# Cross-attention and expert FFN on one core: key rows moved straight from the parts, x normalised by chunk, value and query products among the first maxima

## The chip, the cores and the metric

One core of a Trainium2 chip runs the whole program. The metric is the time of one execution on the device, in microseconds (us), given as the median of several runs.

## The reference, cut to what matters

```python
h = layernorm(x)                       # x: 2048 tokens x 256
q, k, v = h @ wq + bq, ctx @ wk + bk, ctx @ wv + bv      # ctx: 1601 keys x 256
score = einsum('bhqd,bhkd->bhqk', q, k) / sqrt(16)       # 16 heads of 16
x = x + (softmax(score) @ v) @ wo + bo
h = layernorm(x); e = argmax(mean(h) @ Wr + br)          # one of 8 experts
x = x + relu(h @ W1[e] + b1[e]) @ W2[e] + b2[e]
```

## The kernel before, in words

The 2048 tokens are four chunks of 512 (NC), the 16 heads four groups of four (NG), and a chunk's work on a group is a unit. A group has two pairs of heads; the two heads of a pair lie in the two halves of the partitions (from 0 and from 64), so that two score products run at once.

Queries and keys are split into a high and a low part in a rounded format (f32r), and a product of the two is the sum of three terms, `TERMS_Q = "hlh"` against `TERMS_K = "hhl"`. So each head's 16 rows become 48 rows of `kpack` and `qbuf` (both in `r_kq`), and two further rows hold ones against the negated maxima.

The order of the work ahead of the groups is written out by hand in `PRE` (lines 327 to 337): turns of the context (`ctx_t`) and of x (`x_t`), products of keys (`k`, halves b=0 and b=1 of the heads), values (`v`, 13 tiles) and queries (`q`). PE makes each (`before`, L1131: the lines 1127, 1151, 1157 and 1168), ACT takes it out of PSUM (L748 to L772) and writes the high part, DVE or POOL subtract for the low part (L900, L665, L679), and POOL adds the bias of the values (L673). The first `GAP` of `PRE` stand ahead of the first maximum; the rest, from query product (0, 1) on, stand among the first maxima as `steps`.

The rows of `kpack` come by way of HBM: SP stores the two parts, the high one twice (`store_k`, L489), into `k_terms`, waits until they have landed, and loads 48 rows at a time (`load_k`, L497). Queries go the same way (`store_q` L506, `load_q` L514).

DVE normalises x (statistics in `layer_stats`, L905 and L908; chunks 1 to 3 at L925 and L928) before the first maximum.

Then come the maxima. `ITEMS` is the list of items: a quarter of the keys against a tile of 128 tokens for one pair of heads (`max_scores`, L1193, two products side by side), of which DVE reduces both halves at once (`take_max`, L953). 32 such items make a unit, then a "turn" brings the negated maxima into rows. PE begins item n when DVE has taken item n-2. `NFIRST` = 48 items go ahead of the groups, each followed by its share of `steps` or, where it has none, by `KEEP_FIRST[1]` fillers (`keep_first`, L1303: products that nobody reads). `KEEP_FIRST[0]` fillers stand ahead of the first item. After them each group follows a written order of scores (L1211), maxima and products with the values (L1231).

Of the kernel before, what the change touches and what calls it, by code (L numbers as in the profile page):

```python
# [5 lines left out]
def cross_attention_then_expert_ffn(  # L6
# [104 lines left out]
    POOL_SPLITS = [0, 2]  # L111


    STATS_AT = (13, 14, 20)
    LN_AT = 8
# [4 lines left out]
    KEEP_FIRST = (24, 2)  # L120

    ctx = ExitStack()
    with ctx:
# [11 lines left out]
        def sem(name):  # L135
            return ctx.enter_context(nc.semaphore(name))
# [57 lines left out]
        sel = sb("sel", [H, CB, P])  # L194
# [15 lines left out]
        eps_sb = sb("eps_sb", [P, 1])  # L210
        den_flat = sb("den_flat", [P, H * QC // P])
# [15 lines left out]
        k_dram = nc.dram_tensor("k_terms", (C, NT, KEYS), fp32, kind="Internal").ap()  # L227
# [15 lines left out]
        x_s = [sem(f"x_loaded{n}") for n in range(NC)]  # L243
        small_s = sem("small_loaded")
# [3 lines left out]
        sel_s = sem("selection_half_ready")  # L248
        fills_s = sem("fills_ready")
        v_s = sem("v_biased")  # L250
        krows_s = sem("rows_of_ones_ready")
# [11 lines left out]
        kstored_s = [sem(f"k_stored{g}") for g in range(NG)]  # L263
# [186 lines left out]

        @block.sync
        def _(sp):
# [25 lines left out]
            for n in range(1, NC):  # L478
                load_x(n)
            sp.dma_start(wo_sb[:, :, :], wo_in.rearrange("(b p) n -> p b n", p=P)).then_inc(wo_s, 16)  # L480

            def runs(terms):

                return [("hl".index(p), terms.index(p), terms.count(p)) for p in "hl"]

            def store_k(b, part, rows, stored):

                _, t, count = runs(TERMS_K)[part]
                sp.dma_start(k_dram[b * P + rows.start:b * P + rows.stop, t:t + count, :],  # L489
                             k_part[rows, part:part + 1, b, :].bitcast(fp32).broadcast_to(  # L490
                                 [rows.stop - rows.start, count, KEYS])).then_inc(stored, 16)

            def load_k(g):

                src = k_dram[g * HG * D:(g + 1) * HG * D, :, :].rearrange("(j a d) t k -> a (d t) j k", j=GP, a=2)
                for a in range(2):
                    sp.dma_start(kpack[HALF * a:HALF * a + KR, g * GP:(g + 1) * GP, :].bitcast(fp32),  # L497
                                 src[a]).then_inc(left_s[g], 16)
# [42 lines left out]
            for b in range(CB):  # L541
                groups = range(b * HB // HG, (b + 1) * HB // HG)
                if b == 0:
                    store_q(0, b)

                sp.wait_ge(high_s, STAGED.index(("k", len(KN) - 1, b)) + 1)
                half = [slice(k * HG * D, (k + 1) * HG * D) for k in range(len(groups))]
                store_k(b, 0, half[0], kstored_s[groups[0]])
                for n in range(len(KN)):
                    wait_split(sp, STAGED.index(("k", n, b)))  # L550
                store_k(b, 1, half[0], kstored_s[groups[0]])
                store_k(b, 0, half[1], kstored_s[groups[1]])
                sp.wait_ge(kstored_s[groups[0]], 32)
                if b == 0:

                    sp.wait_ge(krows_s, 32)
                load_k(groups[0])
                if b == 0:
                    sp.wait_ge(qout_s[0], 32)
                    load_q(groups[0], 0)  # L560
                store_k(b, 1, half[1], kstored_s[groups[1]])
                sp.wait_ge(kstored_s[groups[1]], 32)
                load_k(groups[1])
                if b == 0:
                    load_q(groups[1], 0)
            store_q(0, 1)
            sp.wait_ge(qout_s[0], CB * 32)
            for g in range(HB // HG, NG):
                load_q(g, 0)

# [57 lines left out]
        def _(pool):  # L628
            pool.memset(ident[:, :], 0.0).then_inc(ident_s, 1)
# [5 lines left out]
            pool.memset(sel[:, :, :], 1.0).then_inc(ident_s, 1)  # L635
            for b in range(CB):

                s_b = sel[:, b, :]
                pool.wait_ge(ident_s, 5 + b)
                pool.affine_select(out=s_b, in_=s_b, compare_op=ALU.is_ge, fill=0.0, base=D * b * HB,  # L640
                                   pattern=[[1, P]], channel_multiplier=-D).then_inc(sel_s, 1)
                pool.wait_ge(sel_s, b + 1)
                pool.affine_select(out=s_b, in_=s_b, compare_op=ALU.is_ge, fill=0.0, base=D - 1 - D * b * HB,
                                   pattern=[[-1, P]], channel_multiplier=D).then_inc(ident_s, 1)
# [6 lines left out]
            for a in range(2):  # L651
                ones = slice(HALF * a + KR, HALF * a + ROWS)
                pool.dma_start(kpack[ones, 1:NP, :].bitcast(fp32),
                               kpack[ones, 0:1, :].bitcast(fp32).broadcast_to([ROWS - KR, NP - 1, KEYS])
                               ).then_inc(krows_s, 16)
            pool.memset(v_all[:, :, :], 1.0).then_inc(fills_s, 1)
            pool.wait_ge(fills_s, 4)
            for i in BY_POOL[:BY_POOL.index(SHARED)]:
                kind, n, b = STAGED[i]
                o, w = span(kind, n)  # L660
# [7 lines left out]
            pool.wait_ge(small_s, 80)  # L668
            for n in range(KT):
                rows = P if n < KT - 1 else KLAST  # L670
                v = v_all[0:rows, n, 0:H * VW].rearrange("p (h w) -> p h w", w=VW)[:, :, 0:D]
                wait_taken(pool, pre_at("v", n, 0))
                pool.tensor_tensor(v, v, b_row[0:rows, :].rearrange("p (h d) -> p h d", h=H), ALU.add).then_inc(v_s, 1)  # L673
            for i in range(SHARED, len(STAGED)):
                kind, n, b = STAGED[i]
                o, w = span(kind, n)
                cols = slice(o, o + w)
                pool.wait_ge(high_s, i + 1)
                pool.tensor_tensor(q_part[:, 1, b, cols], stage[:, i % STAGES, :],  # L679
                                   q_part[:, 0, b, cols].bitcast(fp32), ALU.subtract).then_inc(parts_p, 1)  # L680
# [782 lines left out]
```

## Time and profile before

| what | value |
|---|---|
| median of 3 runs | 757.66 us (756.89 to 759.18) |
| the profiled execution | 758.89 us, of which its span 756.8 us |
| PE busy | 739.0 us, 98% of the span |
| DVE, ACT, POOL busy | 591.2, 538.0, 83.6 us |
| DMA | 39.30 MB |
| granted TensorE clock, mean | 0.998 |

The span is the time from the first to the last instruction. The chain of waits gives PE 93% of it. A group of 33 us repeats 16 times from 103 us on; the work that the diff touches lies ahead of that.

### The profile page before, as it was taken

To read this page: it belongs to the slowest core of one execution; us is meant where nothing else is said; L and a number is where in the kernel's file an instruction comes from. 1 tells how busy PE (TensorE), PEld (TensorE's weight loads), DVE (VectorE), ACT (ScalarE), POOL (GpSimd) and SP (SyncE) were. 2 spreads that over 40 slices of the span, in tenths; PEclk is the share of its full clock that TensorE was granted. 3 is DMA by queue.
4 is the path that set the end of the run, shared out by engine and by line. 5 is a ranking of instruction groups with operands and counts; after the bars stand their busy time and mean duration, and the time that the engine had idled before them with its cause. 6 is when DMAs were issued, how large, how long until landed. Compare 5 with 4: busy or idle time off the path is not lost.

```text
span 756.8 us, 14867 instructions
## 1 busy us (share of the span) xinstructions
PE 739.0 (98%) x6074; PEld 397.1 (52%) x6074; DVE 591.2 (78%) x789; ACT 538.0 (71%) x1000; POOL 83.6 (11%) x111
## 2 busy tenths in 40 slices
PE   5999999999999999999999999999999998999998
PEld 4754444444444444444444444444444444779988
DVE  2758889999999999999999999999997136754341
ACT  3612278888898888988888888888889865383450
POOL 5421214100000021000002100000210000062000
PEclk9999999999999999999999999999999999999999
DMA  9888780000101010010101001010100000030011
GB/s 234 212 164 227 192 299 10 23 23 8 31 2 32 22 40 23 8 31 2 32 23 39 25 6 31 2 32 2 39 6 4 10 1 9 14 105 1 29 36 49
DMA packets 23907, 39.30 MB, mean 52 GB/s; under 512 B 4731, under 2 KB 13764, under 8 KB 23840
## 3 DMA queue, kind: packets, MB, share of 16 engines
q1 hardware_dynamic: 21022, 33.97, 17.0%
q0 software_dynamic: 1792, 4.18, 1.9%
q8 instruction: 48, 0.79, 0.4%
q10 hardware_dynamic: 1026, 0.21, 0.2%
q14 instruction: 19, 0.16, 0.1%
HBM read 22.27 MB, written 13.50 MB: 47 GB/s over the span
## 4 chain that ended last, share of the span: by engine, by line
PE 93%; DVE 3%; DMA 2%; ACT 1%; issue 0%; SPq 0%; DVEq 0%; ACTq 0%
PE ps L1231 29%; PE ps L1211 22%; PE ps L1193 17%; PE ps L1303 3%; PE ps L1168 2%; PE ps L1268 2%; PE ps L1422 2%; PE ps L1420 2%; PE ps L1421 2%; PE ps L1400 2%; PE ps L1401 2%; PE ps L1405 2%; PE ps L1151 2%; PE ps L1157 1%; PE ps L1127 1%; DVE part_max L953 1%
## 5 line engine op out<-in xcount | busy, mean ns | idle before, releaser
L953 DVE TENSOR_REDUCE part_max<-ps 128x2 f32<-128x804 f32 x512 | 482.9, 990 | 38.2 <-PE ps L1193 30.5
L806 ACT ACTIVATE r_p<-ps 128x512 f32<-128x512 f32 (+1 forms) x832 | 441.7, 596 | 83.7 <-PE ps L1211 66.5
L1231 PE MATMUL ps<-r_p,v_all 128*32 128x256 f32 (+2 forms) x3200 | 252.8, 399 | 0.7 <-ACT r_c L786 0.3
L1211 PE MATMUL ps<-r_kq 50*128 50x512 f32 (+1 forms) x832 | 229.0, 458 | 1.7 <-ACT r_p L806 1.6
L1193 PE MATMUL ps<-r_kq 48*128 48x402 f32 x1024 | 217.9, 397 | 0.8 <-DVE part_max L953 0.8
L1211 PEld LDWEIGHTS ps<-r_kq 50*128 50x128 f32 (+1 forms) x832 | 107.4, 180 | 118.9 <-ACT r_p L806 91.2
L1193 PEld LDWEIGHTS ps<-r_kq 48*128 48x128 f32 x1024 | 99.5, 184 | 81.8 <-issue 44.7
L1231 PEld LDWEIGHTS ps<-r_p,v_all 128*32 128x32 f32 (+1 forms) x3200 | 68.0, 108 | 102.1 <-issue 66.0
L1095 DVE TENSOR_TENSOR hid<-r_c,hid 128x512 fp32r<-128x512 f32 x32 | 24.7, 780 | 35.9 <-ACT hid L852 35.7
L865 ACT ACTIVATE r_c<-ps,b_sb 128x512 f32<-128x512 f32 x32 | 21.9, 687 | 27.2 <-PE ps L1405 24.6
L1422 PE MATMUL ps<-w_high,hid 128*128 128x256 f32 x128 | 36.0, 281 | 0.0
L1421 PE MATMUL ps<-w_low,hid 128*128 128x256 f32 x128 | 36.0, 281 | 0.0
L1420 PE MATMUL ps<-w_high,hid 128*128 128x256 f32 x128 | 36.0, 281 | 0.0
L1059 DVE TENSOR_TENSOR xs<-ps,xs 128x256 f32<-128x256 f32 x16 | 6.8, 424 | 36.5 <-PE ps L1268 36.5
L767 ACT ACTIVATE r_p<-ps,bq_sb 128x512 f32<-128x512 f32 x8 | 5.5, 687 | 39.5 <-PE ps L1168 39.5
L696 POOL DMA_DIRECT2D den_flat<-denominators x3 | 1.8, 587 | 264.6 <-DMA r_c<-r_c 264.6
L718 POOL TENSOR_TENSOR xs<-xs,b_row 128x256 f32<-128x256 f32 x16 | 17.2, 1117 | 113.1 <-DMA b_row<-in_L_ffn_b 113.1
L1303 PE MATMUL ps<-k_part 128*128 128x512 f32 x84 | 27.7, 432 | 0.0
L1400 PE MATMUL ps<-x_high,w_high 128*128 128x512 f32 x64 | 25.3, 396 | 1.4 <-ACT w_high L843 1.4
L1401 PE MATMUL ps<-x_low,w_high 128*128 128x512 f32 x64 | 25.4, 396 | 0.0
L1420 PEld LDWEIGHTS ps<-w_high,hid 128*128 128x128 f32 x128 | 24.1, 188 | 0.1
L1421 PEld LDWEIGHTS ps<-w_low,hid 128*128 128x128 f32 x128 | 24.1, 188 | 0.1
(117 smaller groups left out, 467.2 us busy)
## 6 DMA issues: line engine op xcount, KB each, us to landing
r_kq<-q_terms SPq DMA_DIRECT2D x32, 192.0 KB, 3.6
r_kq<-k_terms SPq DMA_DIRECT2D x8, 600.4 KB
q_terms<-q_part SPq DMA_DIRECT2D x8, 512.0 KB, 4.5
k_terms<-k_part SPq DMA_DIRECT2D x4, 800.5 KB, 11.0
xs<-in_x SPq DMA_DIRECT2D x4, 512.0 KB, 12.0
q_terms<-q_part SPq DMA_DIRECT2D x8, 256.0 KB, 4.6
xs<-in_x POOLq DMA_DIRECT2D x1, 2048.0 KB, 12.2
out_x<-xs SPq DMA_DIRECT2D x16, 128.0 KB, 1.7
```

The source lines that it names most:

```text
L806: act.activation(probs[0:rows, s % PR, j, :], ps[0:rows, e % NE, :], ACT.Exp, scale=SCALE).then_inc(prob_s, 1)
L953: dve.reduce_max(part_max[:, unit % 2, :, j, t, quarter], ps[:, bank:bank + 2, 0:MW], AX.X).then_inc(max_s, 1)
L1095: dve.tensor_tensor(hid[:, 1, c % 2, f, :], hid_raw[:, i % 4, :], hid[:, 0, c % 2, f, :].bitcast(fp32), ALU.subtract).then_inc(hid_low_s, 1)
L1193: last = pe.matmul(ps[:, bank + a, 0:MW], qbuf[half, g * GP + j, t * P:(t + 1) * P], kpack[half, g * GP + j, o:o + MW], start=True, stop=True)
L1211: pe.matmul(ps[0:rows, e % NE, :], kpack[half, pair, kt * P:kt * P + rows], qbuf[half, pair, :], start=True, stop=True).then_inc(score_s, 1)
L1231: last = pe.matmul(ps[j * COL:(j + 1) * COL, V_BANK, cols], v, probs[0:rows, s % PR, j, cols], start=(kt == 0), stop=(kt == KT - 1 and par ...
L1303: pe.matmul(ps[:, V_BANK, :], k_part[:, 0, 0, 0:P], k_part[:, 0, 0, 0:QC], start=True, stop=True)
L1400: pe.matmul(ps[:, i % 4, :], w1_high[:, b, rows], x_high[:, b, cols], start=(b == 0), stop=False)
L1401: pe.matmul(ps[:, i % 4, :], w1_high[:, b, rows], x_low[:, c, b, :], start=False, stop=False)
L1420: pe.matmul(y, h, w2_high[:, f, :], start=(f == 0), stop=False)
L1421: pe.matmul(y, h, w2_low[:, f, :], start=False, stop=False)
L1422: last = pe.matmul(y, l, w2_high[:, f, :], start=False, stop=(f == FT - 1))
```

## The change

The rows of `kpack` no longer go through HBM. Each move (`move_k`, `move_q`) takes one head's 16 rows of one part straight to every third of the 48 rows of one term: 12 moves a group. For group 0 SP moves the first heads of both pairs and POOL the second heads, pair 0 ahead of pair 1, with their query rows (`first_rows`); SP moves groups 1 to 3. PE waits by pair (`first_s`, `first_p`). The queries of the other groups and chunks still go through HBM.

x's chunks 1 to 3 are loaded by POOL after these moves. DVE takes a chunk's statistics after maxima 4, 12 and 16, and its offset (minus mean times the reciprocal) after 7, 15 and 21; ACT takes the three roots and normalises (`NORMAL_AFTER`). Two value products stay ahead of the first maximum; eleven go among the first maxima, each in two halves (kb 0 and 1), as the query products do, one step after each of the first 42 items. Fillers: 4 ahead of the first maximum in place of 24, and after the last six items alone. POOL splits keys 0 and the four of the second half of the heads, DVE the rest.

```diff
-    POOL_SPLITS = [0, 2]
-    STATS_AT = (13, 14, 20)
-    LN_AT = 8
+    POOL_SPLITS = [0, 5, 6, 7, 8]
+    V_EARLY = 2
+    BETWEEN = ["v 2", "q 0 1", "v 3", "v 4", "v 5", "v 6", "x_t 1", "v 7", "q 1 0", "v 8", "q 1 1", "x_t 2", "v 9",
+               "q 2 0", "v 10", "q 2 1", "x_t 3", "v 11", "q 3 0", "v 12", "q 3 1"]
+    ONES_AFTER = ("v", 6, 0)
+    STATS_ITEMS = {4: 1, 12: 2, 16: 3}
+    OFFSET_ITEMS = {7: 1, 15: 2, 21: 3}
+    ROOT_AFTER = {("v", 3, 0): 1, ("x_t", 1, 1): 2, ("v", 8, 0): 3}
+    NORMAL_AFTER = {("v", 5, 0): 1, ("q", 1, 0): 2, ("x_t", 2, 1): 3}
-    KEEP_FIRST = (24, 2)
+    KEEP_FIRST = (4, 2)
...
+        K_MOVES = 2 * GP * NT
+        def move_q(eng, j, a, p, landed):
+            rows = slice((2 * j + a) * D, (2 * j + a + 1) * D)
+            for t in [t for t in range(NT) if TERMS_Q[t] == p]:
+                eng.dma_start(qbuf[HALF * a + t:HALF * a + KR:NT, j, :].bitcast(fp32),
+                              q_part[rows, "hl".index(p), 0, 0:QC].bitcast(fp32)).then_inc(landed, 16)
+        def move_k(eng, g, j, a, p, landed):
+            b, r = divmod(g * HG + 2 * j + a, HB)
+            for t in [t for t in range(NT) if TERMS_K[t] == p]:
+                eng.dma_start(kpack[HALF * a + t:HALF * a + KR:NT, g * GP + j, :].bitcast(fp32),
+                              k_part[r * D:(r + 1) * D, "hl".index(p), b, :].bitcast(fp32)).then_inc(landed, 16)
+        def first_rows(eng, j, halves, landed):
+            eng.wait_ge(high_s, STAGED.index(("q", 0, 0)) + 1)
+            for a in halves:
+                move_q(eng, j, a, "h", landed)
+            wait_split(eng, STAGED.index(("q", 0, 0)))
+            for a in halves:
+                move_q(eng, j, a, "l", landed)
+            eng.wait_ge(fills_s, 3)
+            for p in "hl":
+                wait_k(eng, 0, p)
+                for a in halves:
+                    move_k(eng, 0, j, a, p, landed)
...
+            for j in range(GP):
+                first_rows(sp, j, [0], first_s[j])
+            store_q(0, 0)
+            for g in range(1, NG):
+                for p in "hl":
+                    wait_k(sp, g * HG // HB, p)
+                    for j in range(GP):
+                        for a in range(2):
+                            move_k(sp, g, j, a, p, left_s[g])
...
+                if i == BY_POOL[1]:
+                    for j in range(GP):
+                        first_rows(pool, j, [1], first_p[j])
+                    load_x(1)
+                    pool.dma_start(b_row[:, :], bv_in.partition_broadcast(P)).then_inc(bv_s, 16)
...
+                if i == BY_POOL[3]:
+                    load_x(2)
+                    load_x(3)
...
+                if n in STATS_ITEMS:
+                    c = STATS_ITEMS[n]
+                    dve.wait_ge(x_s[c], 16)
+                    layer_stats(range(c * TQ, (c + 1) * TQ))
+                if n in OFFSET_ITEMS:
...
+                    dve.wait_ge(sqrt_s, c + 1)
+                    dve.reciprocal(rstd[:, t0:t1], sd[:, t0:t1]).then_inc(rstd_s, 1)
+                    dve.wait_ge(rstd_s, c + 1)
+                    dve.scalar_tensor_tensor(off_x[:, t0 - TQ:t1 - TQ], mv[:, t0:t1, 0], -1.0, rstd[:, t0:t1],
+                                             ALU.mult, ALU.mult).then_inc(off_s0, 1)
...
+                if unit == 0 and (t, quarter) == (0, 0):
+                    pe.wait_ge(first_s[j], 2 * NT * 16)
+                    pe.wait_ge(first_p[j], 2 * NT * 16)
...
-                keep_first(KEEP_FIRST[1] if made == upto else 0)
+                keep_first(KEEP_FIRST[1] if made == len(steps) else 0)
```

PE's order from the last key products to the third maximum, before (L1157 value products, L1127 turns of x, L1303 fillers, L1193 a maximum's pair, L1168 half a query product):

```order
L1151 MATMUL ps<-r_p 128x400 x6
L1157 MATMUL ps<-r_p 128x256 x24
L1157 MATMUL ps<-r_p 65x256 x2
L1127 MATMUL ps<-ident,xs 128x128 x8
L1303 MATMUL ps<-k_part 128x512 x24
L1193 MATMUL ps<-r_kq 128x402 x2
L1303 MATMUL ps<-k_part 128x512 x2
```

And now (L1189 keys, L1195 values, L1348 fillers, L1238 a maximum's pair, L1209 half a query product):

```order
L1189 MATMUL ps<-r_p 128x400 x6
L1195 MATMUL ps<-r_p 128x256 x4
L1348 MATMUL ps<-k_part 128x512 x4
L1238 MATMUL ps<-r_kq 128x402 x2
L1195 MATMUL ps<-r_p 128x256
L1238 MATMUL ps<-r_kq 128x402 x2
L1209 MATMUL ps<-xn_t,r_p 128x512
```

Of 26 value matmuls 22 have moved behind the first maximum, one after each pair, with the turns of chunk 1; 20 of the 24 fillers are gone.

SP's order from the last load of weights, before (L506 and L489 stores to HBM, L497 and L514 loads):

```order
L477 DMA r_p<-in_L_xattn_wv 128x2x256
L456 DMA xs<-in_x 128x4x256 x3
L480 DMA wo_sb<-in_L_xattn_wo 128x2x256
L506 DMA q_terms<-q_part 128x2x512
L506 DMA q_terms<-q_part 128x512
L489 DMA k_terms<-k_part 64x2x1601
L489 DMA k_terms<-k_part 64x1601
L497 DMA r_kq<-k_terms 48x2x1601 x2
L514 DMA r_kq<-q_terms 48x2x512 x2
```

And now (L468 and L475 the moves of query and key rows):

```order
L524 DMA r_p<-in_L_xattn_wv 128x2x256
L468 DMA r_kq<-q_part 16x512 x3
L475 DMA r_kq<-k_part 16x1601 x3
L532 DMA q_terms<-q_part 128x2x512
L475 DMA r_kq<-k_part 16x1601 x12
L540 DMA r_kq<-q_terms 48x2x512 x2
L475 DMA r_kq<-k_part 16x1601 x24
```

The rows of the first pairs stand first (the two rows of three come twice, once for each pair), without a store and a load; x and the output weights are gone from this place.

DVE's order from its subtractions on, now (L938 subtractions, L979 a maximum, L943 and L946 statistics, L1017 and L1019 reciprocal and offset); before, all statistics and the normalising stood ahead of the first maximum:

```order
L938 TENSOR_TENSOR k_part<-r_p,k_part 128x400 x2
L979 TENSOR_REDUCE part_max<-ps 128x2 x5
L943 BN_STATS st<-xs 128x6 x4
L946 BN_AGGR mv<-st 128x2 x4
L979 TENSOR_REDUCE part_max<-ps 128x2 x3
L1017 RECIPROCAL rstd<-sd 128x4
L1019 SCALAR_TENSOR_TENSOR off_x<-mv,rstd 128x4
```

Chunk 1's statistics have moved behind five maxima and its offset behind three more; those of chunks 2 and 3 follow in the same way.

## Rows read from the trace of the kernel before

**Rows 1.** Chain of waits, 28 to 104 us: start us, us, what.
```profile
28.80 11.27 PE ps L1157 x52
40.06 0.88 PE ps L1127 x8
40.94 5.59 PE ps L1303 x24
...
59.94 0.59 PE ps L1127 x4
...
102.15 1.01 DVE part_max L953
```

**Rows 2.** Timeline of SP: start us, us, line and transfer, count.
```profile
32.87 2.48 SPq L497 DMA_DIRECT2D r_kq<-k_terms  x2
...
235.70 2.45 SPq L538 DMA_DIRECT2D r_c<-r_c  x4
```

**Rows 3.** Waits of SP's queue, 0 to 120 us: total, times, longest us.
```profile
SPq L497 <- DMA k_terms<-k_part: 33.2, 4, 11.0
```

**Rows 4.** Timeline of PE, first maxima: start us, us, operation.
```profile
46.46 0.45 PE L1193 MATMUL ps<-r_kq 48*128 48x402 f32 x2
...
47.50 0.45 PE L1193 MATMUL ps<-r_kq 48*128 48x402 f32 x2
...
48.54 0.45 PE L1193 MATMUL ps<-r_kq 48*128 48x402 f32 x2
...
49.98 0.45 PE L1193 MATMUL ps<-r_kq 48*128 48x402 f32 x2
```

**Rows 5.** Timeline of DVE, 12 to 75 us.
```profile
12.96 0.17 DVE L917 RECIPROCAL rstd<-sd 128x4 f32<-128x4 f32 x1
...
23.31 0.58 DVE L900 TENSOR_TENSOR k_part<-r_p,k_part 128x400 fp32r<-128x400 f32 x1 [0.76 <-ACT k_part L772]
...
30.52 1.40 DVE L905 BATCH_NORM_STATS2 st<-xs 128x6 f32<-128x256 f32 x4
31.96 0.38 DVE L908 BATCH_NORM_AGGREGATE mv<-st 128x2 f32<-128x6 f32 x4
...
58.94 7.09 DVE L953 TENSOR_REDUCE part_max<-ps 128x2 f32<-128x804 f32 x7 [0.44 <-PE ps L1193]
...
71.41 3.08 DVE L953 TENSOR_REDUCE part_max<-ps 128x2 f32<-128x804 f32 x3 [0.43 <-PE ps L1193]
```

**Rows 6.** Timeline of ACT, 21 to 31 us.
```profile
21.49 0.63 ACT L772 ACTIVATE q_part<-r_p 128x512 fp32r<-128x512 f32 x1
...
24.09 0.54 ACT L772 ACTIVATE k_part<-r_p 128x400 fp32r<-128x400 f32 x1
...
30.57 0.39 ACT L757 ACTIVATE v_all<-ps 128x256 f32<-128x256 f32 x1 [0.30 <-PE ps L1157]
```

**Rows 7.** Timeline of POOL, its own transfers.
```profile
240.06 0.56 POOL L696 DMA_DIRECT2D den_flat<-denominators  x1 [104.37 <-DMA r_c<-r_c]
...
268.42 4.04 POOL L703 DMA_DIRECT2D rec_rows<-reciprocals  x8 [1.46 <-DMA reciprocals<-den_flat]
```

**Rows 8.** DMA issues of the span: count, KB each, median us to landing.
```profile
xs<-in_x SPq DMA_DIRECT2D x4, 512.0 KB, 12.0
...
rec_rows<-reciprocals POOLq DMA_DIRECT2D x24, 64.0 KB, 2.8
```

**Rows 9.** Windows: stretch, us, busy PE, PEld, DVE, ACT, POOL; clock, DMA share, GB/s.
```profile
46.50:72.00 25.50, 25.50 (x95) 10.87 (x94) 21.47 (x22) 5.15 (x8) 3.80 (x3) 1.00 0.93 209
...
624.00:628.00 4.00, 2.36 (x19) 0.96 (x12) 0.56 (x2) 3.89 (x7) 0.00 (x0) 0.93 0.00 0
628.00:631.00 3.00, 3.00 (x14) 1.22 (x13) 1.03 (x3) 0.55 (x2) 0.00 (x0) 0.53 0.00 0
```

**Rows 10.** Timeline of PE, the same product of attention and output weights twice.
```profile
622.32 1.13 PE L1268 MATMUL ps<-wo_sb,r_c 128*128 128x256 f32 x4
...
627.56 2.08 PE L1268 MATMUL ps<-wo_sb,r_c 128*128 128x256 f32 x4
```

More of the change, by code:

```diff
@@ L247, in cross_attention_then_expert_ffn @@
         ident_s = sem("ident_ready")
-        sel_s = sem("selection_half_ready")
         fills_s = sem("fills_ready")
         v_s = sem("v_biased")
+        first_s = [sem(f"pair{j}_first_half_moved") for j in range(GP)]
+        first_p = [sem(f"pair{j}_second_half_moved") for j in range(GP)]
+        off_s0 = sem("offsets_ready")
+        xn_a = sem("xn_ready_act")
         krows_s = sem("rows_of_ones_ready")
@@ L477, in _ @@
             sp.dma_start(w_qkv[:, 2, :, :], wv_in.rearrange("(b p) n -> p b n", p=P)).then_inc(wv_s, 16)
[L478 to L498, printed above, removed]
             def store_q(n, b):
@@ L539, in move_att @@
                                  att_raw[j * COL:j * COL + D, g, :]).then_inc(left_s[g], 16)
[L541 to L558, printed above, removed]
-                    sp.wait_ge(qout_s[0], 32)
[L560 to L565, printed above, removed]
+            for j in range(GP):
[7 more added lines that the diff above has]
+                            move_k(sp, g, j, a, p, left_s[g])
+                if g == 1:
+                    sp.wait_ge(qout_s[0], 32)
+                    load_q(g, 0)
+            for j in range(GP):
+                sp.wait_ge(first_s[j], 2 * NT * 16)
+                sp.wait_ge(first_p[j], 2 * NT * 16)
+            sp.sem_inc(left_s[0], K_MOVES * 16)
+            sp.sem_inc(q_s[0], 32)
             store_q(0, 1)
@@ L650, in _ @@
             pool.wait_ge(fills_s, 3)
[L651 to L655, printed above, removed]
             pool.memset(v_all[:, :, :], 1.0).then_inc(fills_s, 1)
@@ L666, in _ @@
                                    ALU.subtract).then_inc(parts_p, 1)
[L668 to L680, printed above, removed]
+            for i in range(NEED, len(PRE)):
+                kind, n, b = PRE[i]
+                if kind == "v":
+                    rows = P if n < KT - 1 else KLAST
+                    v = v_all[0:rows, n, 0:H * VW].rearrange("p (h w) -> p h w", w=VW)[:, :, 0:D]
+                    pool.wait_ge(bv_s, 16)
+                    wait_taken(pool, i)
+                    pool.tensor_tensor(v, v, b_row[0:rows, :].rearrange("p (h d) -> p h d", h=H), ALU.add).then_inc(v_s, 1)
+                elif kind == "q":
+                    s = STAGED.index(PRE[i])
+                    o, w = span(kind, n)
+                    cols = slice(o, o + w)
+                    pool.wait_ge(high_s, s + 1)
+                    pool.tensor_tensor(q_part[:, 1, b, cols], stage[:, s % STAGES, :],
+                                       q_part[:, 0, b, cols].bitcast(fp32), ALU.subtract).then_inc(parts_p, 1)
+                if PRE[i] == ONES_AFTER:
+                    for a in range(2):
+                        ones = slice(HALF * a + KR, HALF * a + ROWS)
+                        pool.dma_start(kpack[ones, 1:NP, :].bitcast(fp32),
+                                       kpack[ones, 0:1, :].bitcast(fp32).broadcast_to([ROWS - KR, NP - 1, KEYS])
+                                       ).then_inc(krows_s, 16)
             pool.wait_ge(pre_s, len(PRE))
+            pool.wait_ge(rows_s[0], 64)
             pool.dma_start(xs[:, :, :], x_in[0].rearrange("(t p) c -> p t c", p=P)).then_inc(xr_s, 16)
@@ L770, in _ @@
                         act.wait_ge(qout_s[n - QR], CB * 32)
+                        for j in range(GP if n == QR else 0):
+                            act.wait_ge(first_s[j], 2 * NT * 16)
+                            act.wait_ge(first_p[j], 2 * NT * 16)
                     act.wait_ge(pre_a, taken_before(i, True))
@@ L1155, in before @@
                     rows = P if n < KT - 1 else KLAST
-                    for kb in range(CB):
+                    for kb in range(CB) if part is None else [part]:
                         last = pe.matmul(ps[0:rows, bank, 0:C], ctx_t[:, kb, n * P:n * P + rows],
```

95 lines of the change are left out of this document (49 added, 46 removed).

## The prediction

> **What bounds the kernel now.** I read the page first (PE is busy 98% of the span), then the chain of waits, then each engine's timeline from 20 to 104 us, because the diff touches nothing behind that. Up to 103 us the chain lies on PE almost alone [rows 1]: key products until 28.80, 11.27 us of value products (26 matmuls in 52 records, 0.43 us each), 0.88 us of turns of x, and 5.59 us of 24 filler matmuls (0.233 us each), whose product nobody reads. Only then, at 46.46, does the first maximum begin. The fillers stand where PE would otherwise wait for group 0's rows: SP issues the loads of group 0 at 32.87, after its stores to HBM have landed [rows 2], and its queue spends 33.2 us in four such waits [rows 3].
>
> From 46.46 to 103.16 run the 48 first maxima. Their pace is PE's: 1.04 us from one pair of score matmuls to the next where two fillers stand between them, 1.44 us where half a query product does [rows 4]. DVE's reduction alone would take 7.09 / 7 = 1.013 us [rows 5]. So the stretch ahead of the first maximum is bound by PE's order and by the route of the rows through HBM, and the stretch of the first maxima by PE at a pace hardly above DVE's.
>
> **The change part by part.** *Ahead of the first maximum.* Out of PE's order there go eleven value products (22 matmuls, 9.5 us), the turns of chunk 1 (0.88 us) and 20 fillers (4.7 us). Key products end at 28.80 as before; two value products follow, 1.73 us, to 30.53. PE then waits until ACT has taken the second of them (its bank belongs to the maxima): 30.57 + 0.39 = 30.96 [rows 6]. Four fillers make 31.9. That is when PE can begin, if the rows are there.
>
> *Are pair 0's rows there?* Each half is six moves, 3 of queries (16 rows of 2 KB) and 3 of keys (16 rows of 6.4 KB), one half issued by SP, the other by POOL. The high part of the queries is ready at 21.49 + 0.63 = 22.12, of the last keys at 24.09 + 0.54 = 24.63 [rows 6], and the low part one subtraction of DVE later (0.58 [rows 5], about 25.3). Moves of this kind, 16 rows from SBUF to SBUF, are the outputs' rows in the trace: four take SP 2.45 us to issue, 0.61 us each, from 235.70 [rows 2], and POOL, which waits for them, goes on at 240.06 [rows 7], 1.9 us after the last was issued. POOL issues eight 16-row moves in 4.04 us, 0.51 us each [rows 7], and each lands 2.8 us after its issue [rows 8], so they overlap. By these rows POOL's last move for pair 0 is issued at about 25.9 and lands by 28.7, SP's by 28.5; three times the bytes per row adds perhaps 1 us. I take 29.7, that is 2.2 us ahead of PE, and a cost of nothing; the cover is the two value products and the fillers, and without them the wait would begin at 29.
>
> The Trainium skill speaks against these moves: its page "DMA: Bandwidth & Descriptors", section "Rules for kernel authors", has many small transfers gathered into one large one, since under 64 KB most of the time is overhead, and its "Anatomy of one DMA" gives about 2.0 us and the bytes by 436 GB/s for each. Six moves of a half one after another would by that be an estimated 12.9 us, rows at about 35 and a total of about 750.5. The trace's moves overlap, so I keep my sum.
>
> *The first maxima.* One step of the order now follows each of the first 42, half a value product, half a query product or four turns. A value half takes the place of two fillers (0.47 us) and costs 0.43: PE's pace there is 1.00, under DVE's 1.013. A query half keeps PE at 1.44; four turns take 0.59 [rows 1], a pace of 0.97. But DVE now does the statistics of three chunks in this stretch: 1.40 + 0.38 = 1.78 us each, and for each a reciprocal of 0.17 [rows 5], a product of the same size and two hand-overs, 0.45 us. Before, these lay under PE's value products, where DVE was free.
> - Items 0 to 21 are DVE's: 22 x 1.013 = 22.3; three statistics 5.3; three offsets 1.3; and 0.8 where two query halves come early, after items 2 and 3, and PE is the later one. Sum 29.7.
> - Items 22 to 47 are as before: there from 71.41 + 1.03 = 72.4 [rows 5] to 103.16, that is 30.7. Then, 7 query halves, 2 turns and 11 filler items stood in items 22 to 41 (23.5 us); now 8 query halves at 1.44 and 12 others at 1.013 (23.7). So 30.9. The last six keep their fillers.
> - The first reduction starts 0.5 us after PE begins, 32.4. End: 32.4 + 29.7 + 30.9 = 93.0 in place of 103.16: **10.2 us earlier**, though the stretch itself is 4 us longer.
>
> *x by chunk.* Chunks 1 to 3 leave SP's queue for POOL's, behind POOL's twelve moves: 25.9 + 6 x 0.51 = 28.9, so chunk 1 is issued at about 29.5. DVE asks for it after item 4, at 32.4 + 5 x 1.013 + 0.8 = 38.3. The nearest rows are 2.8 us and 12.0 us to landing [rows 8]; the 12.0 are of loads in a queue that still held the contexts. At 29.5 the engines carry only the moves of pair 1 and group 1, so I take 6 us, 35.5, and no cost; the upper bound gives 41.5, a cost of 3.2. While DVE waits there, its reductions, and two items later PE, wait too. ACT's normalising, 12 activations of the size of its 0.39 us [rows 6], and its three roots are 5.6 us over the whole stretch, and ACT was busy there for 5.15 us in 25.5 [rows 9].
>
> *The other queues.* Past its moves for pair 0 and 1, SP issues 36 key moves at 0.61 us, some 22 us, and 11 more transfers, and is done near 60. Group 1 is needed at item 32, near 74, group 2 at item 64. SP's next wait, for item 35, comes later than that. POOL's four splits of the second key half follow its loads and end near 36; they gate only group 2. The ones' rows, x's reload and the output weights have tens of us. Removing those loads from the first 20 us may let the second context tile land earlier: between 0 and 0.5 us, and I take 0.
>
> **The sum.** The profiled execution took 758.9 us; minus 10.2 is 748.7. The median of the runs shown is 1.2 lower than that execution, 757.7, so the figure for a median is **747.5**. Behind 103 us nothing changes, and PE, busy throughout, carries the shift to the end.
>
> **The rivals.**
> - *The moves don't overlap.* If each POOL move took its 2.8 us alone, six from 22.1 would land at 38.9, 7.0 later than PE can begin: 754.5. For it: the keys' moves are larger than any of the kind in the trace. Against it: eight moves issued in 4.04 us, each 2.8 to its landing [rows 7, 8]. The Trainium skill's rule above is this mechanism at a smaller price.
> - *Chunk 1 is late*, by the 12.0 us row: 3.2 more, 750.7. For it: SP's key moves share the engines.
> - *PE's clock drops in the new pauses.* PE may be two items ahead of DVE, so each statistics of 1.78 us leaves it idle for up to that. From 624 to 628 PE was idle 1.64 of 4 us, and over the next 3 us the granted clock was 0.53 (half speed, 1.2 in place of 2.4 GHz); four matmuls took 2.08 in place of 1.13 us [rows 9, 10]. One such drop at up to 1.5 us gives 749.0, three 752.0. Against it: DVE's pace hides a part of each.
> - *Slower: chunk 1 starved.* If the x load gets through only in the gaps of SP's key moves, it lands when those end, near 54; DVE stands from 38.3 to 54, 15.7 us: 763.2. It turns the sign from a landing at 48.5 (38.3 + 10.2). Against it: SP issues 102 KB each 0.61 us, 168 GB/s, and from 46.5 to 72 the same queue moved 209 [rows 9].
>
> **How the numbers follow.** Forecast 0.54, moves apart 0.07, chunk 1 late 0.14, clock 0.18, starved 0.04, the rest 0.03 for waits I don't see. The range goes down by the lighter start (0.5), by the 0.8 of the early query halves if DVE's lag hides them, and by the spread of the runs (0.8): 745.4. Up it takes in a late chunk and the clock drops: 753.0. About 0.3% is what a measurement of this kernel can tell from no change; moves apart, the late chunk and the clock still are faster by more, so faster 0.91, same 0.04, slower 0.05.
>
> **What would show it.** Right: the first maximum between 31.5 and 32.5; no wait of PE for a move of rows; DVE busy in one piece from there to item 21, with three statistics among the reductions; the first value product of the groups near 93.5. Wrong: PE idle ahead of the first maximum (moves), DVE idle ahead of its second statistics (chunk 1), a granted clock under 1.00 between 30 and 95, or a group's start that waits for anything but PE.

## The result, and the profile after

The changed kernel takes 755.08 us (median of 15 runs, 750.39 to 757.54), the kernel before, beside it on the same chip, 758.85 (15 runs, 756.81 to 762.68). The ratio is 0.9947, 95% interval [0.9931, 0.9962]: faster by 0.5%, 3.8 us, where 10.2 us were forecast. The profiled execution took 754.86 us, its span is 753.1 (756.8 before) and its mean granted clock 0.982 (0.998 before). One clock matters for all that follows: TensorE's granted clock, which is 1.00 (2.4 GHz) or 0.50 (1.2 GHz); the times of one kernel differ from run to run in large part by how long it is 0.50. A change from 1.00 to 0.50 is called a fall below. A median is of all runs, a ratio of the fast runs of both kernels (those within 1.5% of the fastest of their kernel), so it can differ from the quotient of the medians.

The timeline of PE in the changed kernel (start us, us, operation; in brackets the idle time ahead of it):

```profile
26.76 1.89 PE L1195 MATMUL ps<-r_p 128*128 128x256 f32 x8
29.43 1.16 PE L1348 MATMUL ps<-k_part 128*128 128x512 f32 x4 [0.78 <-ACT v_all L791]
30.52 0.45 PE L1238 MATMUL ps<-r_kq 48*128 48x402 f32 x2
...
36.80 0.70 PE L1195 MATMUL ps<-r_p 128*128 128x256 f32 x2
...
40.84 0.45 PE L1238 MATMUL ps<-r_kq 48*128 48x402 f32 x2 [2.34 <-DVE part_max L979]
41.22 1.22 PE L1195 MATMUL ps<-r_p 128*128 128x256 f32 x2
42.37 0.70 PE L1238 MATMUL ps<-r_kq 48*128 48x402 f32 x2
...
59.69 2.07 PE L1209 MATMUL ps<-xn_t,r_p 128*128 128x512 f32 x2
61.69 0.45 PE L1238 MATMUL ps<-r_kq 48*128 48x402 f32 x2
```

Its first maximum begins at 30.52 in place of 46.46 [rows 4], and PE waits for no row ahead of it, only 0.78 us for ACT. Then, at 38.50, PE stands for 2.34 us, and from the second instruction behind it on everything takes longer, 1.6 to 1.7 times by these rows: half a value product 1.22 in place of 0.70, a pair of maxima 0.70 in place of 0.45. The timeline of DVE and the chain of waits say what PE stood for, the windows say what came of it:

```profile
31.02 3.01 DVE L979 TENSOR_REDUCE part_max<-ps 128x2 f32<-128x804 f32 x3 [7.66 <-PE ps L1238]
...
35.90 1.00 DVE L979 TENSOR_REDUCE part_max<-ps 128x2 f32<-128x804 f32 x1 [0.43 <-PE ps L1238]
38.09 1.41 DVE L943 BATCH_NORM_STATS2 st<-xs 128x6 f32<-128x256 f32 x4 [1.19 <-DMA xs<-in_x]
39.53 0.38 DVE L946 BATCH_NORM_AGGREGATE mv<-st 128x2 f32<-128x6 f32 x4
...
67.07 4.95 DVE L979 TENSOR_REDUCE part_max<-ps 128x2 f32<-128x804 f32 x5 [0.16 <-PE ps L1238]
```

The chain of waits (start us, us, what):

```profile
27.77 10.30 DMA xs<-in_x
...
38.09 1.42 DVE st L943 x4
...
39.91 0.89 DVE part_max L979
...
40.84 0.45 PE ps L1238 x2
```

Windows (stretch, us, busy PE, PEld, DVE, ACT, POOL; granted clock, DMA share, GB/s):

```profile
36.00:41.00 5.00, 2.66 (x12) 1.21 (x11) 3.77 (x11) 1.52 (x4) 2.39 (x4) 1.00 1.01 333
41.00:61.50 20.50, 20.50 (x48) 8.84 (x48) 15.13 (x32) 4.89 (x11) 5.34 (x8) 0.50 0.81 168
61.50:98.00 36.50, 36.45 (x140) 15.70 (x139) 29.74 (x36) 21.66 (x40) 12.70 (x13) 1.00 0.68 198
...
621.50:628.00 6.50, 6.50 (x26) 3.00 (x27) 1.03 (x3) 2.46 (x5) 0.00 (x0) 0.50 0.00 0
```

POOL issued chunk 1 of x at 27.77, it landed 10.30 us later; DVE, done with item 4 at 36.90, waited 1.19 us for it and then did 1.8 us of statistics. PE, which may be two items ahead, stood. The clock records give the low level from 41.15 to 61.63, 20.48 us in which PE is listed as busy without a gap. In the kernel before it was busy without a gap from 46.5 to 72 as well, at 1.00 [rows 9]. The first value product of the groups, with which the first maxima are over, came at 98.11 (103.59 before), by PE's timelines, now and before:

```profile
98.11 1.07 PE L1276 MATMUL ps<-r_p,v_all 128*32 128x512 f32 x8
```

```profile
103.59 1.06 PE L1231 MATMUL ps<-r_p,v_all 128*32 128x512 f32 x8
```

So 5.5 of the forecast 10.2 us were left there, and 1.8 more went behind it, 1.5 of them at the last group: a pause of PE of 1.65 us, which stood in the kernel before too (1.64), was followed by 6.83 us at half clock, not by the 3.41 of the kernel before [rows 9]. The same product begins 5.08 us earlier than before ahead of that pause (617.24 for 622.32 [rows 10]) and 3.54 us earlier behind it (641.68 for 645.22). PE's timeline there, now and then before:

```profile
617.24 1.13 PE L1313 MATMUL ps<-wo_sb,r_c 128*128 128x256 f32 x4
...
621.45 0.79 PE L1256 MATMUL ps<-r_kq 50*128 50x512 f32 x1 [1.65 <-ACT r_p L844]
...
641.68 1.10 PE L1313 MATMUL ps<-wo_sb,r_c 128*128 128x256 f32 x4 [0.30 <-DVE r_c L1091]
```

```profile
645.22 1.10 PE L1268 MATMUL ps<-wo_sb,r_c 128*128 128x256 f32 x4 [0.30 <-DVE r_c L1053]
```

### The profile page after: what moved, and what is told of

It reads as the page before. It is cut to its first block, busy times and chain, and to the rows that moved or that the text cites. A ratio compares the mean times of both kernels' runs of the same rounds, so it can differ in the third digit from the quotient of the medians.

```text
span 753.1 us, 14808 instructions
## 1 busy us (share of the span) xinstructions
PE 733.6 (97%) x6006; PEld 387.6 (51%) x6006; DVE 582.6 (77%) x779; ACT 544.8 (72%) x1014; POOL 92.1 (12%) x125
## 4 chain that ended last, share of the span: by engine, by line
PE 90%; DVE 3%; DMA 3%; ACT 1%; issue 1%; POOL 0%; SPq 0%; POOLq 0%; DVEq 0%; ACTq 0%
PE ps L1276 29%; PE ps L1256 22%; PE ps L1238 17%; PE ps L1313 2%; PE ps L1209 2%; PE ps L1469 2%; PE ps L1468 2%; PE ps L1467 2%; PE ps L1447 2%; PE ps L1448 2%; PE ps L1452 2%; PE ps L1195 2%; PE ps L1165 2%; DMA xs<-in_x 1%; DVE part_max L979 1%; DMA r_p<-in_ctx 1%
## 5 line engine op out<-in xcount | busy, mean ns | idle before, releaser
L979 DVE TENSOR_REDUCE part_max<-ps 128x2 f32<-128x804 f32 x512 | 482.6, 991 | 43.7 <-PE ps L1238 36.8
L1238 PE MATMUL ps<-r_kq 48*128 48x402 f32 x1024 | 220.7, 401 | 3.2 <-DVE part_max L979 3.1
L1238 PEld LDWEIGHTS ps<-r_kq 48*128 48x128 f32 x1024 | 100.6, 186 | 87.6 <-issue 41.8
L1133 DVE TENSOR_TENSOR hid<-r_c,hid 128x512 fp32r<-128x512 f32 x32 | 25.1, 793 | 35.5 <-ACT hid L890 35.2
L1467 PEld LDWEIGHTS ps<-w_high,hid 128*128 128x128 f32 x128 | 24.1, 188 | 0.1
L1469 PEld LDWEIGHTS ps<-w_high,hid 128*128 128x128 f32 x128 | 24.1, 188 | 0.0
L1195 PE MATMUL ps<-r_p 128*128 128x256 f32 (+1 forms) x52 | 20.8, 497 | 0.0
```

What stands on the lines that cost most here:

```text
L979: dve.reduce_max(part_max[:, unit % 2, :, j, t, quarter], ps[:, bank:bank + 2, 0:MW], AX.X).then_inc(max_s, 1)
L1133: dve.tensor_tensor(hid[:, 1, c % 2, f, :], hid_raw[:, i % 4, :], hid[:, 0, c % 2, f, :].bitcast(fp32), ALU.subtract).then_inc(hid_low_s, 1)
L1195: last = pe.matmul(ps[0:rows, bank, 0:C], ctx_t[:, kb, n * P:n * P + rows], w_qkv[:, 2, kb, :], start=(kb == 0), stop=(kb == CB - 1))
L1238: last = pe.matmul(ps[:, bank + a, 0:MW], qbuf[half, g * GP + j, t * P:(t + 1) * P], kpack[half, g * GP + j, o:o + MW], start=True, stop=True)
L1467: pe.matmul(y, h, w2_high[:, f, :], start=(f == 0), stop=False)
L1469: last = pe.matmul(y, l, w2_high[:, f, :], start=False, stop=(f == FT - 1))
```

## The experiments

The theory: PE's pause at item 4 brings the clock down, the work behind it does not bring it back soon, and this costs what is missing. All kernels but one are edits of the changed kernel; ratios are to the kernel before, with 95% intervals.

**x for chunk 1 early, by SP.**

```diff
 SP:   sp.dma_start(w_qkv[:, 2, :, :], wv_in...).then_inc(wv_s, 16)
+      load_x(1)
 POOL: first_rows(pool, j, [1], first_p[j])
-      load_x(1)
```

> Edit: the changed kernel, but chunk 1 of x is loaded by SP right behind the value weights, as in the kernel before, not by POOL behind its twelve moves. Nothing else moves.
> Theory (the clock): in the changed kernel PE stood 2.34 us ahead of 40.84, because DVE waited 1.19 us for chunk 1 and then did 1.8 us of its statistics; from 41.15 to 61.63 the granted clock was 0.50, an item took 1.78 us in place of 1.01, and DVE's item 21 ended 66.6 in place of about 61. If it is the wait for x that makes the pause long enough, DVE's wait is gone here, PE's pause shrinks to about 1.1 us, the clock stays at 1.00, the first maxima end near 91.5 (97.70 in the changed kernel), and the time is 5 to 6 us lower, about 749.5.
> Rival 1 (the statistics alone are enough): the pause of about 1.1 us still brings the clock down; the end of the first maxima is 96 to 97 and the time 1 us lower at most.
> Rival 2 (the slow stretch has nothing to do with the pause; half value products and maxima run at half clock by themselves): clock 0.50 again for some 20 us, end 96.5, gain 1.2 us.

749.69 us (746.07 to 753.97, 6 runs), ratio 0.9877 [0.9845, 0.9909]. DVE's wait is gone, PE's pause is 1.05 us, and in the profiled run the clock fell all the same, at 42.66, for 17.07 us; the first value product came at 96.25. Timeline and window:

```profile
40.45 0.45 PE L1238 MATMUL ps<-r_kq 48*128 48x402 f32 x2 [1.05 <-DVE part_max L979]
...
42.94 1.22 PE L1195 MATMUL ps<-r_p 128*128 128x256 f32 x2
```

```profile
42.70:59.70 17.00, 17.00 (x40) 7.24 (x38) 13.19 (x29) 4.49 (x10) 3.28 (x6) 0.50 0.79 153
```

17.07 and 3.41 us (the last group's) at half clock make a mean of 0.986 over 749.4, which is what this run shows. One of the two runs at 746.07 has a mean of 0.998, next to no fall, and is 5 us faster than the profiled one; but the other has 0.993, some 10 us at half clock, and the same time, so the mean clock alone does not give the time. The median is the one that the theory gave, but not for its reason: the late x lengthens the pause, yet the statistics alone (rival 1) are enough for a fall in most runs.

**Fillers in the pauses.**

```diff
-  keep_first(KEEP_FIRST[1] if made == len(steps) else 0)
+  keep_first(KEEP_FIRST[1] if made == len(steps) else {6: 10, 14: 8, 18: 8}.get(n, 0))
```

> Edit: the changed kernel with fillers in PE's order where it waits for DVE's statistics: 10 after item 6's step, 8 after item 14's and 8 after item 18's (0.233 us each at full clock). Nothing is computed earlier or later than in the changed kernel, and DVE's waits stay.
> Theory (the clock): PE is busy through the pauses, the clock stays at 1.00, items 7 to 21 take DVE's 1.01 us in place of 1.78. DVE still stands 1.19 us for chunk 1. First maxima end near 92.5 (97.70 in the changed kernel), time about 5 us lower, 750.
> Rival (the work of the stretch itself holds the clock at half, or the slow stretch is DVE's): 26 fillers more change nothing or cost up to 3 us; end 97.5 to 100, time 755 to 758.

747.82 us (746.93 to 748.87, 4 runs), ratio 0.9865 [0.9849, 0.9881], mean clock 0.998 to 1.000 in every run. DVE still waited 0.89 us for x. With PE busy through the pauses the slow stretch is gone (PE's timeline to the first value product of the groups, then windows):

```profile
38.87 2.66 PE L1348 MATMUL ps<-k_part 128*128 128x512 f32 x10
41.47 0.45 PE L1238 MATMUL ps<-r_kq 48*128 48x402 f32 x2
...
93.56 1.06 PE L1276 MATMUL ps<-r_p,v_all 128*32 128x512 f32 x8
```

```profile
36.00:41.00 5.00, 5.00 (x22) 3.22 (x22) 3.64 (x11) 2.00 (x4) 1.55 (x3) 1.00 1.01 306
41.00:61.50 20.50, 20.37 (x82) 10.61 (x81) 18.43 (x37) 8.74 (x19) 8.16 (x11) 1.00 0.83 183
```

These fillers compute nothing that is used, and 26 matmuls are added, yet the kernel is 6.2 us faster (0.9947 less 0.9865, of 758 us). This is the run that shows the clock as the cause: 82 matmuls in the stretch where the changed kernel made 48.

**All statistics ahead of the first maximum.**

```diff
 SP:   sp.dma_start(w_qkv[:, 2, :, :], wv_in...).then_inc(wv_s, 16)
+      for c in range(1, NC):
+          load_x(c)
 POOL:
-      load_x(1)
...
-      load_x(2)
-      load_x(3)
 DVE:
+      for c in range(1, NC):
+          dve.wait_ge(x_s[c], 16)
+          layer_stats(range(c * TQ, (c + 1) * TQ))
       for n in range(NITEMS):
           take_max(n)
-          if n in STATS_ITEMS:
...
```

> Edit: the changed kernel, but chunks 1 to 3 of x are loaded by SP behind the value weights, as in the kernel before, and DVE does their statistics ahead of the first maximum, where it was idle for 7.66 us (23.4 to 31.0). Only the offsets (0.4 us each) stay among the maxima.
> Theory (the clock, and DVE's statistics): no pause of PE among the first 22 items, clock 1.00; items 0 to 21 take 22 x 1.013 + 3 x 0.45 + 0.8 = 24.4 us, items 22 to 47 30.6. First maximum at 30.5 to 32 (the loads may take back the 1.2 us by which the contexts land earlier now), so the first maxima end at 86 to 88 in place of 97.70, and the time is about 10 us lower, 744 to 746.
> Rival (value halves among maxima hold the clock at half whatever stands before them): half clock for some 20 us again, end 94 to 96, time 751 to 753.
> Another way to lose: chunk 3 lands later than about 27; the first reduction then waits for its statistics, and PE with it, 1.8 us or more.

741.65 us (741.30 to 741.91, 5 runs), ratio 0.9777 [0.9764, 0.9790], clock 0.998 in each. The expectation's 86 to 88 for the end of the first maxima and its 744 to 746 were near; the time is lower still. DVE's timeline, the window and PE's timeline at the first value product:

```profile
23.36 1.40 DVE L941 BATCH_NORM_STATS2 st<-xs 128x6 f32<-128x256 f32 x4
...
28.20 0.38 DVE L944 BATCH_NORM_AGGREGATE mv<-st 128x2 f32<-128x6 f32 x4
31.11 3.01 DVE L977 TENSOR_REDUCE part_max<-ps 128x2 f32<-128x804 f32 x3 [2.53 <-PE ps L1235]
```

```profile
31.00:61.50 30.50, 30.37 (x119) 13.82 (x118) 27.42 (x34) 15.41 (x33) 12.57 (x17) 1.00 0.83 164
```

```profile
86.96 1.06 PE L1273 MATMUL ps<-r_p,v_all 128*32 128x512 f32 x8
```

All three chunks had landed by 26.8, the statistics fit into DVE's idle 7.66 us, PE has no pause behind the first maximum, and half value products among maxima run at full clock through the whole stretch. They do not bring the clock down by themselves.

**A query product into the pause.**

```diff
-BETWEEN = ["v 2", "q 0 1", "v 3", "v 4", "v 5", ...
+BETWEEN = ["v 2", "v 3", "v 4", "q 0 1", "v 5", ...
...
-ROOT_AFTER = {("v", 3, 0): 1, ...
+ROOT_AFTER = {("v", 4, 0): 1, ...
```

> Edit: the changed kernel with one step moved in the order of the steps: the two halves of the second query product of chunk 0 come after items 6 and 7 (behind value steps 3 and 4) in place of items 2 and 3. The first of them then lies where PE waits for DVE's statistics of chunk 1. No instruction is added.
> Theory (the clock): PE's pause shrinks from 2.34 us to about 1.0, and two query halves follow the dip, behind which the clock rose in the changed kernel. Either the clock never falls, or it rises within some 6 us: first maxima end at 91.5 to 94, time 4 to 6 us lower, 749 to 751. The two early query halves no longer make PE the later one at items 2 and 3 (0.8 us, part of that gain).
> Rival (the clock is low because of the work between the maxima, value halves): it falls a little later and stays down till the next query halves; end 96 to 97, time at most 1.5 us lower.

755.76 us (744.85 to 776.68, 10 runs), ratio 0.9923 [0.9886, 0.9961]: no better than the changed kernel, and a miss. Five runs have the changed kernel's mean clock of 0.982, the fastest has 0.998, the slowest 0.85, which stays unexplained. Without the two query halves, DVE was done with item 4 at 35.9, but x landed where it had, or 0.5 us later; DVE's wait grew to 2.71 us. PE made the first of the moved halves at 36.84 and then stood, for 3.43 us: the pause was lengthened, not filled (DVE's timeline, PE's):

```profile
30.91 5.03 DVE L979 TENSOR_REDUCE part_max<-ps 128x2 f32<-128x804 f32 x5 [7.66 <-PE ps L1238]
38.65 1.41 DVE L943 BATCH_NORM_STATS2 st<-xs 128x6 f32<-128x256 f32 x4 [2.71 <-DMA xs<-in_x]
```

```profile
36.84 1.12 PE L1209 MATMUL ps<-xn_t,r_p 128*128 128x512 f32 x2
41.40 0.70 PE L1238 MATMUL ps<-r_kq 48*128 48x402 f32 x2 [3.43 <-DVE part_max L979]
```

In the profiled run the clock was low from 40.67 for 30.72 us, though five query halves begin in that time. Query halves are no sure way back.

**Fillers inside the slow stretch.**

```diff
-  keep_first(KEEP_FIRST[1] if made == len(steps) else 0)
+  keep_first(KEEP_FIRST[1] if made == len(steps) else 4 if 8 <= n < 12 else 0)
```

> Edit: the changed kernel with four fillers after each of items 8 to 11, that is inside the stretch of half clock and behind the pause, which is left as it is. It asks what ends the low stretch.
> Theory (the work of the stretch holds the clock low: maxima of 48 rows and half value products): with 16 full-size matmuls among four items the clock rises about when they are done, near 50 in place of 61.63. The fillers cost some 5 us at half clock, the early rise gives back about the same; time 753 to 757.
> Rival (the low stretch lasts 17 to 31 us whatever PE does in it: 20.48 in the changed kernel, 17.07 and 30.72 in two experiments): the clock rises at 57 or later, and the time is 4 to 7 us above the changed kernel's, 759 to 762.

752.51 us (750.03 to 760.08, 6 runs), ratio 0.9923 [0.9894, 0.9951]. In the profiled run, the slowest of them, the clock fell at 41.45 behind a pause of 2.65 us and rose at 48.27, after 6.83 us, while the second four fillers ran. At the next statistics PE stood 1.12 us, and the clock fell again, for 13.65 us (windows, then PE's timeline):

```profile
41.50:48.00 6.50, 6.50 (x17) 3.70 (x15) 3.58 (x6) 0.39 (x1) 2.11 (x3) 0.50 1.01 261
48.30:58.30 10.00, 8.88 (x43) 5.18 (x41) 6.68 (x14) 4.23 (x9) 2.57 (x4) 1.00 0.86 160
58.60:72.00 13.40, 13.40 (x24) 4.43 (x22) 8.66 (x19) 3.98 (x9) 2.62 (x3) 0.50 0.66 147
```

```profile
57.23 0.44 PE L1238 MATMUL ps<-r_kq 48*128 48x402 f32 x2 [1.12 <-DVE part_max L979]
```

The work of the stretch thus seems to have a part in how long it lasts: with full-size fillers in it the first fall lasted 6.83 us, without them 20.48. The other five runs agree, with means of 0.991 to 0.995, some 7 to 14 us at half clock in all, where the changed kernel's 15 runs have 0.977 to 0.986. The second fall shows why filling one pause would not do.

**Without the first fillers** (on top of the statistics ahead).

```diff
-KEEP_FIRST = (4, 2)
+KEEP_FIRST = (0, 2)
```

> Edit: the experiment with the statistics ahead of the first maximum, without the four fillers before the first maximum.
> Theory: those fillers (1.17 us) cover no wait for rows, since pair 0's rows are there; PE's pause ahead of the first maximum stays at the 0.78 us of its wait for ACT, at most 1.2, and DVE is free. If the clock stays, the first maximum begins 0.9 to 1.1 us earlier, and the time is 740.6 to 740.8 (741.65 with the fillers).
> Rival 1 (the rows): pair 0's keys land about 29.7; PE then waits for them, and nothing is gained, 741.3 to 741.7.
> Rival 2 (the clock): a pause of about 1 us was enough in one experiment; the clock falls ahead of the first items and stays low for some 15 to 20 us, and the time is 746 to 749, unsteady from run to run.

739.99 us (739.29 to 740.65, 4 runs), ratio 0.9769 [0.9738, 0.9800], the lowest median of all, 17.5 us under the kernel before. What the four fillers cost is not shown by the times, since the two ratios' intervals overlap; that PE does without them is. PE goes from the value products to the first maximum with 0.88 us of wait for ACT and none for rows, and the clock stays (PE's timeline):

```profile
27.39 1.89 PE L1192 MATMUL ps<-r_p 128*128 128x256 f32 x8
30.16 0.45 PE L1235 MATMUL ps<-r_kq 48*128 48x402 f32 x2 [0.88 <-ACT v_all L789]
```

**The value bias back on ACT's queue.**

```diff
 POOL:
-  pool.dma_start(b_row[:, :], bv_in.partition_broadcast(P)).then_inc(bv_s, 16)
 ACT:
+  act.dma_start(b_row[:, :], bv_in.partition_broadcast(P)).then_inc(bv_s, 16)
   act.dma_start(wr_sb[:, :, :], wr_in...).then_inc(small_s, 16)
```

> Edit: the changed kernel with the value bias loaded from ACT's queue at the program's start, as in the kernel before, in place of POOL's queue behind chunk 1. It asks why the second context tile lands at 9.1 to 9.4 in every kernel with the change (10.3 before), although the loads of x put back there in one experiment did not delay it.
> Theory (the bias broadcast to 128 partitions lies in the way of the contexts): the tile lands near 10.3 again and the key products end up to 1 us later.
> Rival (POOL's or another start): it lands at 9.1 to 9.4 as in the changed kernel. Also, POOL's first value bias (4.5 us of wait in the changed kernel) is no longer late, which costs nothing there. Time 753 to 758 either way, by the clock.

751.35 us, one run. The second context tile's turns begin at 9.91; in the other variants of the changed kernel at 9.11 to 9.42, in the kernel before at 10.34 (PE's timeline):

```profile
9.91 1.97 PE L1165 MATMUL ps<-ident,r_p 128*128 128x128 f32 x8 [2.24 <-DMA r_p<-in_ctx]
```

That is about half of the difference; the rest stays open. The pause at item 4 was 1.05 us here, the clock low for 17.07 us: DVE did not wait for x (POOL's three loads of x landed 8.5 to 9.7 us after their issue, 9.5 to 11.2 in the changed kernel), so the statistics alone were enough a second time.

**The kernel before, without its fillers.**

```diff
-KEEP_FIRST = (24, 2)
+KEEP_FIRST = (0, 2)
```

> Edit: the kernel before, without the 24 fillers ahead of its first maximum (nothing else). PE then stands there for about 5.6 us until group 0's rows are loaded.
> Theory (a pause ahead of the first maxima drops the clock, and these maxima keep it low): the clock falls at about 46 and stays at half for 15 us or more; where two fillers stand between maxima (1.04 us an item) it takes about 1.9; first value product of the groups 5 us or more later than 103.59, and the time 4 to 8 us above the kernel before.
> Rival (the low stretch is a matter of the half value products alone): the clock falls for some 3.4 us as at the last group; the time is at most 2 us higher.
> Rival (no drop): time unchanged within 0.5 us.

762.57 us (761.38 to 764.15, 5 runs), ratio 1.0073 [1.0047, 1.0099]: taking away 24 matmuls whose product nobody reads makes the old kernel 0.7% slower. PE waits 5.57 us for rows, the clock is low from 43.81 for 10.24 us, not 15 or more, and the first value product comes at 106.53, 2.9 us later, not 5 (PE's timeline, then the window):

```profile
45.94 0.70 PE L1193 MATMUL ps<-r_kq 48*128 48x402 f32 x2 [5.57 <-DMA r_kq<-q_terms]
...
106.53 1.06 PE L1231 MATMUL ps<-r_p,v_all 128*32 128x512 f32 x8
```

```profile
46.00:54.00 8.00, 8.00 (x18) 3.17 (x18) 3.99 (x4) 0.00 (x0) 0.00 (x0) 0.50 0.82 136
```

**Without the last fillers too.**

```diff
-KEEP_FIRST = (4, 2)
+KEEP_FIRST = (0, 0)
```

> Edit: the experiment with the statistics ahead of the first maximum and without the fillers before it, now also without the two fillers after each of the last six first maxima, where PE has no steps left.
> Theory (those items are PE's: 1.28 us an item with fillers and a score product, DVE idle 0.28 each): five items fall to DVE's 1.01, so the first maxima end about 1.2 us earlier; PE's gaps there are short and full-size score products lie between, so the clock stays. Time about 738.7 (739.99 with them).
> Rival (the clock): the gaps bring it down as the other pauses did, by 3.4 to 10 us of half clock; time 741.5 to 745, unsteady from run to run.
> Rival (ACT, whose table load and exponentials begin there, is what the groups wait for): no change, 739.6 to 740.4.

749.62 us (742.59, 743.68, 755.54 and 757.12): the rival was right about the clock. The lower two runs are where it put them (741.5 to 745); the upper two, with means of 0.971 and 0.968, some 44 to 48 us at half clock, lie far above. In the fastest of them, the profiled one, PE waits 1.50 us for ACT's exponentials and the clock falls from 82.87 for 6.83 us (PE's timeline, then the window):

```profile
81.73 0.50 PE L1253 MATMUL ps<-r_kq 50*128 50x512 f32 x1 [1.50 <-ACT r_p L842]
```

```profile
83.00:89.50 6.50, 6.11 (x24) 2.50 (x22) 4.24 (x5) 2.32 (x6) 0.00 (x0) 0.50 0.93 284
```

## Why the prediction was wrong, step by step

**Where it was right.** The moves from SBUF to SBUF overlap (POOL issued its last three key moves 0.48 us apart; its six key moves landed a median of 4.2 us after their issue), and pair 0's rows were there: PE waited for none, and with the fillers gone (30.16) still for none. The prediction set against this an estimate from the Trainium skill, page "DMA: Bandwidth & Descriptors", sections "Rules for kernel authors" and "Anatomy of one DMA — SWDGE (gpsimd) path", by which six moves one after another would have put the rows at about 35 and the time at 750.5; the trace does not agree. Items 22 to 47 took 30.6 us (67.07 to 97.70), forecast 30.9. With the clock kept by fillers, the first value product came at 93.56 (forecast near 93.5) and the time was 747.82 (forecast 747.5). Two misses cancel in that: the first maximum began 0.65 us earlier than forecast there, and DVE waited 0.89 us for x.

**The step that failed: the price of a fall of the clock.** The rival was named, with its place (the pause of each statistics). It was priced at "up to 1.5 us" for one, taken from the last group's fall [rows 9, 10], which lasted 3.41 us, and given 0.18; in the sum it stood at nothing. Here one fall lasted 20.48 us. DVE began item 22 at 67.07 in place of 62.1, although the first reduction began 1.4 us sooner than forecast (31.02 for 32.4): items 0 to 21 took 36.1 us, forecast 29.7. Of these 6.4 us 1.2 is the wait for x, the rest the slow stretch: with the clock kept by fillers the same items took 30.8 us, 0.89 of them the wait for x (DVE's timeline with fillers in the pauses):

```profile
31.73 3.01 DVE L979 TENSOR_REDUCE part_max<-ps 128x2 f32<-128x804 f32 x3 [7.68 <-PE ps L1238]
...
62.53 4.95 DVE L979 TENSOR_REDUCE part_max<-ps 128x2 f32<-128x804 f32 x5 [0.16 <-PE ps L1238]
```

The one row of a fall gave its cost there, not what sets its length. "DVE's pace hides a part of each" did not hold either: at half clock an item with half a value product takes PE 1.78 us, and DVE's 1.01 hides nothing. All 15 runs of the changed kernel show means of 0.977 to 0.986, that is 21 to 35 us at half clock each; this was the rule, not a case of 0.18.

**The step beside it: chunk 1, taken to land at 35.5 and to cost nothing.** It was issued at 27.77, earlier than the 29.5 forecast, but took 10.3 us, near the 12.0 of the loads [rows 8] and not 6; DVE came for it at 36.9, not 38.3. The engines carried more than "only the moves of pair 1 and group 1" suggests: their share was 1.01 from 36 to 41, and chunks 2 and 3 had been issued behind it at 30.80, the stores of the queries at 32.10. The direct cost was 1.19 us; the pause it lengthened to 2.34 us was worth more.

**Smaller terms.** The lighter start, taken as 0 with a bound of 0.5, was 1.9, of which 1.4 reached the first maximum: the first of the early value products began at 26.76 in place of 28.64. Of it 1.2 us is the second context tile, and the rest the time at which the clock first rose, 13.84 in this run and 16.42 in that of before; it differs from run to run of one kernel too (13.09 in the kernel before without its fillers, whose start is the same), so that part was luck. "Behind 103 us nothing changes" missed 1.8 us, most of it at the last group: the fall there lasted 6.83 us in this run, 3.41 in the run of before and in most experiments, and did not occur in two of them. The sum closes: 4.6 us lost at the first groups (98.11 less the forecast 93.5) and 1.8 behind them make 6.4; the forecast 10.2 less the 3.7 between the spans is 6.5.

**Falls and what stood before them.** From the profiled runs, the last group left out:

| kernel | PE stood, us, for | half clock, us |
|---|---|---|
| changed | 2.34, DVE | 20.48 |
| x for chunk 1 early | 1.05, DVE | 17.07 |
| bias back | 1.05, DVE | 17.07 |
| query product in the pause | 3.43, DVE | 30.72 |
| fillers in the slow stretch | 2.65, DVE; 1.12, DVE | 6.83; 13.65 |
| before, no fillers | 5.57, DMA | 10.24 |
| statistics ahead, no fillers at all | 1.50, ACT | 6.83 |
| fillers in the pauses; statistics ahead; the same without first fillers | 0.78 to 0.88, ACT | none |

The length does not follow the pause. What the runs show is that no fall came without a pause ahead of it (fill it, and there is no fall); that the work behind it matters is argued from one trace, in which a fall with full-size fillers in it ended early, and from the means of that kernel's runs. Which work ends it, and why the same kernel has a fall in one run and, by its mean clock of 0.998, next to none in another, stays open. Whether chunk 1 would land sooner from another queue at the same time was not tried.

## What to carry to other kernels

When an edit takes away fillers, or work that happened to cover a wait, list each place where TensorE can then stand, and price each by a whole stretch of slow work, not by the shortest fall in the trace. Look for idle time of the engine that makes it wait: here three statistics moved into 7.66 idle us of DVE, and some 13 us came of it beyond the change itself (0.9947 less 0.9777, of 758 us). After such an edit, compare the mean granted clock before the time.

## What was not expected of the hardware

PE is listed as busy for 20.50 of 20.50 us while its clock stays at 0.50. The Trainium skill, page "TensorE: Matmul & The Clock Gate", section "Loop structure matters more than you think", counts DVE's copying out of PSUM, where the next matmuls follow immediately, among what doesn't break TensorE's warmth, and a long wait for a DMA between matmuls among what does. No run here contradicts that, but these runs add a case: PE had to wait for DVE's reductions of PSUM (1.05 to 3.43 us) and for ACT (1.50), and a fall followed, as it followed the wait for a DMA (5.57). And a pause of about 1.64 us at the last group, in every kernel here, was followed by 0, 3.41 or 6.83 us at half clock.
